# Triangular masks in 64 columns with the mask as stationary operand; register maxima from the first part of the scores

## What was changed

The masks are added in two matmuls of 64 columns for each half of the array, with the mask as the stationary operand and a 64x64 identity as the moving one; before, the identity was stationary and the mask was moved in two matmuls of 128 columns into the same columns. The two mask constants change places. The matmuls of the second part of the scores are left out of the register queries' maxima. The costs in the search are set to match.

```diff
--- before.py
+++ after.py
@@ -874,7 +874,7 @@
             u, _, _, _, w, diag, last, _ = rest
             if units[u][0] not in pace.loaded:
                 return False
-            read = pace.take_slots("item", rest, ROWS_TILED, w / 2400 + (0.12 if diag else 0.005), w / 960 + 0.075,
+            read = pace.take_slots("item", rest, ROWS_TILED, w / 2400 + (0.06 if diag else 0.005), w / 960 + 0.075,
                                    pace.loaded[units[u][0]], count=2)
             if last:
                 pace.packed = pace.on_vector(read, 0.8)
@@ -961,7 +961,7 @@
             diag = i != REG_UNIT and n // GPB == CAUSAL and j >= 8 * i and j % 2 == 0
             wide = columns(s) * (1 if i == REG_UNIT else 2)
             made = pace.matmuls(FULL if i == REG_UNIT else ROWS_TILED,
-                                1.7 if i == REG_UNIT else 2 * columns(s) / 2400 + (0.12 if diag else 0.005), *ready)
+                                1.7 if i == REG_UNIT else 2 * columns(s) / 2400 + (0.06 if diag else 0.005), *ready)
             if s == first_of[n] and a == 0 and 1 <= n < 2 * GPB - 2:
                 pace.load_group(n + 2, "kq", made)
             if s == 2 and a == 0:
@@ -985,7 +985,7 @@
             if s in last_step:
                 pace.copied = pace.on_scalar(made, 0.1 if units[u][1] == REG_UNIT else 0.5)
         elif kind == "reg_item":
-            pace.reg_packed = pace.take_slots(kind, event[1:], COLS_TILED, 0.43, 0.61)
+            pace.reg_packed = pace.take_slots(kind, event[1:], COLS_TILED, 0.22, 0.61)
         elif kind == "reg_turn":
             pace.take_slots(kind, event[1:], FULL, 0.06, 0.25, pace.reg_packed + 0.8)
         elif kind == "turn_o":
@@ -998,7 +998,7 @@
     main_left = np.zeros(len(main) + 1)
     for x in range(len(main) - 1, -1, -1):
         event = main[x]
-        us = {"exp": 0.0, "pv": 0.0, "reg_item": 0.43, "turn_o": 0.22, "fin_turn": 0.22, "fin_out": 0.43}.get(event[0], 0.0)
+        us = {"exp": 0.0, "pv": 0.0, "reg_item": 0.22, "turn_o": 0.22, "fin_turn": 0.22, "fin_out": 0.43}.get(event[0], 0.0)
         if event[0] in ("exp", "pv"):
             wide = columns(event[1])
             us = 2 * wide / 2400 if event[0] == "exp" else 4 * wide / 2400 + 2 * SWITCH
@@ -1288,8 +1288,10 @@
                         for x in range(2):
                             for par in range(2):
                                 rows = slice(HALF * par, HALF * (par + 1))
-                                mm = nc.tensor.matmul(slots[:, (k + par) % SLOTS, w - 2 * P:w - P],
-                                                      const["ident_halves"][rows, x, :], const["mask_max"][rows, x, :],
+                                at = w - 2 * P + HALF * x
+                                mm = nc.tensor.matmul(slots[:, (k + par) % SLOTS, at:at + HALF],
+                                                      const["mask_exp"][rows, x, :],
+                                                      const["ident_halves"][rows, x, HALF * x:HALF * (x + 1)],
                                                       start=False, stop=(x == 1))
                                 if x == 1:
                                     mm.then_inc(slot_made, 1)
@@ -1302,12 +1304,11 @@
                     k, n, kb = event[1:]
                     if kb == 0:
                         pe.wait_ge(qr_copied, 1)
-                    for part in range(2):
-                        for h in range(HG):
-                            mm = nc.tensor.matmul(slots[32 * h:32 * h + 32, k % SLOTS, :],
-                                                  qr[:, (n % GPB) * HG // 2 + h // 2, part, h % 2, :],
-                                                  kt[n % BUFS][:, h // 2 * 2 + part, kb * QB:(kb + 1) * QB],
-                                                  start=(part == 0), stop=(part == 1))
+                    for h in range(HG):
+                        mm = nc.tensor.matmul(slots[32 * h:32 * h + 32, k % SLOTS, :],
+                                              qr[:, (n % GPB) * HG // 2 + h // 2, 0, h % 2, :],
+                                              kt[n % BUFS][:, h // 2 * 2, kb * QB:(kb + 1) * QB],
+                                              start=True, stop=True)
                     mm.then_inc(slot_made, 1)
                 elif kind == "reg_turn":
                     k, n = event[1:]
@@ -1354,8 +1355,10 @@
                             for x in range(2):
                                 for par in range(2):
                                     rows = slice(HALF * par, HALF * (par + 1))
-                                    mm = nc.tensor.matmul(pair[:, par, lo:lo + P], const["ident_halves"][rows, x, :],
-                                                          const["mask_exp"][rows, x, :], start=False, stop=(x == 1))
+                                    at = lo + HALF * x
+                                    mm = nc.tensor.matmul(pair[:, par, at:at + HALF], const["mask_max"][rows, x, :],
+                                                          const["ident_halves"][rows, x, HALF * x:HALF * (x + 1)],
+                                                          start=False, stop=(x == 1))
                     mm.then_inc(score_made, 1)
                 elif kind == "pv":
                     s = event[1]
```

## What the kernel has to compute

```python
x  = L0_attn_x
xn = layernorm(x)
# causal attention; v is xn itself; Id and MC are the identity and the causal mean
scores = where(tril, q @ k.T * hd ** -0.5, -inf)
y_a    = (beta * softmax(scores) + alpha * Id - gamma * MC) @ xn
# attention by class: a token is "pos" or not by its similarity to a guide vector
logits = (q * scale) @ k.T
x_pos, x_neg = masked_attn(pos), masked_attn(~pos)    # the 5 register tokens are keys of both
reg_out = (x_pos[:, :5] + x_neg[:, :5]) * 0.5         # register queries see both classes
tok_out = where(pos, x_pos[:, 5:], x_neg[:, 5:])
out = x + y_a + concat(reg_out, tok_out) @ W_proj + b_proj
```

## The kernel as it stood

| | |
|---|---|
| time, two runs | 767.96 and 793.62 us |
| profiled execution: time, span of its slowest core | 768.32 us, 766.2 us |
| TensorE matmuls (PE) | 730.9 us busy, 95% |
| TensorE weight loads (PEld) | 254.6 us, 33% |
| VectorE (DVE) | 610.2 us, 80% |
| ScalarE (ACT) | 476.4 us, 62% |
| chain that ended last | PE 77%, DVE 10%, ACT 4% |

### Profiler output for the unedited kernel

The page is one execution under the profiler, slowest core; times in us unless marked ns, Lnnn a source line. Parts: engine busy times, 40 slices in busy tenths (PEclk is TensorE's granted clock), DMA queues, the critical chain, the costliest instruction groups (busy, mean ns, idle before and its releaser), DMA issues.

```text
span 766.2 us, 15603 instructions; the slowest of 8 cores (760.0 to 766.2 us)
## 1 busy us (share of the span) xinstructions
PE 730.9 (95%) x6464; PEld 254.6 (33%) x6464; DVE 610.2 (80%) x1136; ACT 476.4 (62%) x609; POOL 86.1 (11%) x85
## 2 busy tenths in 40 slices
PE   7899999889999999999999999999999999999997
PEld 3364433334324334333232232223322232222333
DVE  3853088877898998999999999999999999997012
ACT  2363324434776676676767767766777767767772
POOL 4443107655000000000000000000000000000000
PEclk9999999989999999999999999999999999999999
DMA  8945867444702404106006000420000000000001
GB/s 207 312 150 124 173 102 139 117 110 118 132 1 52 76 1 101 33 1 132 2 1 131 2 2 2 85 47 2 2 1 2 1 3 1 2 1 2 2 21 35
DMA packets 26654, 46.49 MB, mean 61 GB/s; under 512 B 6008, under 2 KB 16768, under 8 KB 26456
## 3 DMA queue, kind: packets, MB, share of 16 engines
q1 hardware_dynamic: 26072, 43.92, 24.9%
q0 software_dynamic: 512, 1.57, 1.3%
HBM read 32.48 MB, written 10.51 MB: 56 GB/s over the span
## 4 chain that ended last, share of the span: by engine, by line
PE 77%; DVE 10%; ACT 4%; issue 1%; ACTq 0%
PE att_o_ps L1381 24%; PE att_score L1349 19%; PE att_slot L1282 15%; DVE att_part_max L1576 6%; ACT prob L1492 4%; PE att_score L618 4%; PE att_score L635 4%; PE att_score L612 2%; PE att_slot L1440 1%; PE att_slot L1430 1%; PE att_slot L1307 1%; PE att_slot L1291 1%; PE att_score L1334 1%; DVE att_reg_part L1666 1%; PE att_score L1357 1%
## 5 line engine op out<-in xcount | busy, mean ns | idle before, releaser
L1576 DVE TENSOR_REDUCE att_part_max<-att_slot 128x1 f32<-128x512 f32 (+1 forms) x832 | 506.0, 664 | 57.8 <-PE att_slot L1291 30.6
L1492 ACT ACTIVATE prob<-att_score 128x1024 f32<-128x1024 f32 (+1 forms) x452 | 395.3, 929 | 158.7 <-PE att_score L1349 132.4
L1349 PE MATMUL att_score<-ops_qt,ops_kt 60*128 60x512 bf16 (+7 forms) x1792 | 222.8, 355 | 3.9 <-ACT prob L1492 0.8
L1282 PE MATMUL att_slot<-ops_kt,ops_qt 58*128 58x512 bf16 (+1 forms) x832 | 158.7, 378 | 17.1 <-DVE att_part_max L1576 15.6
L1381 PE MATMUL att_o_ps<-prob,v_f 128*17 128x512 f32 x1024 | 134.4, 598 | 0.0
L1282 PEld LDWEIGHTS att_slot<-ops_kt,ops_qt 58*128 58x128 bf16 x832 | 39.9, 93 | 232.0 <-DVE att_part_max L1576 220.4
L1349 PEld LDWEIGHTS att_score<-ops_qt,ops_kt 60*128 60x128 bf16 (+1 forms) x1792 | 76.9, 95 | 93.4 <-ACT prob L1492 39.6
L1381 PE MATMUL att_o_ps<-prob,v_a 128*17 128x512 f32 (+3 forms) x768 | 80.6, 491 | 0.0
L342 PE MATMUL cls_bank<-ops_kt,w_p 128*128 128x512 f32 x64 | 30.6, 630 | 3.8 <-DMA ops_kt<-in_x_t 2.9
L618 PE MATMUL att_score<-ops_kt,w_p 128*128 128x512 f32 x64 | 31.4, 616 | 0.0
L690 POOL TENSOR_TENSOR prob<-prob 128x512 bf16<-128x512 f32 x24 | 28.3, 1178 | 24.3 <-ACT prob L685 24.3
(11 more groups left out here) (161 smaller groups left out, 445.9 us busy)
## 6 DMA issues: line engine op xcount, KB each, us to landing
ops_kt<-in_x_t SPq DMA_DIRECT2D x16, 512.0 KB, 11.2
k_parts<-prob SPq DMA_DIRECT2D x32, 192.0 KB, 2.9
ops_kt<-k_parts SPq DMA_DIRECT2D x16, 384.0 KB, 8.0
ops_kt<-k_parts SPq DMA_DIRECT2D x16, 256.0 KB
q_parts<-prob SPq DMA_DIRECT2D x16, 192.0 KB, 2.8
ops_qt<-q_parts SPq DMA_DIRECT2D x16, 192.0 KB, 8.9
prob<-in_x_own SPq DMA_DIRECT2D x1, 2048.0 KB, 17.6
ops_kt<-k_parts SPq DMA_DIRECT2D x16, 128.0 KB
```

The costliest lines, as they stand in the source:

```text
L1282: mm = nc.tensor.matmul(slots[:, (k + par) % SLOTS, 0:w], qt[n % BUFS][rows, 2 * a, q0:q0 + P], kt[n % BUFS][rows, 2 * a, kb * QB:kb * QB ...
L1349: mm = nc.tensor.matmul(pair[:, par, lo:QB], kt[n % BUFS][rows, 2 * a + part, j * P:(j + 1) * P], qt[n % BUFS][rows, 2 * a + part, i * QB ...
L1492: nc.scalar.activation(prob[:, s % PRING, heads, lo:QB], score[:, banks, lo:QB], ACT.Exp, scale=SCALE).then_inc(exp_done, 1)
L1576: nc.vector.tensor_reduce(maxima[:, par, a, t, kb:kb + 1], slots[:, (k + par) % SLOTS, 0:w], AX.X, ALU.max).then_inc(slot_used, 1)
```

## Measured

Change in run time: -0.94%.

The kernel after takes 777.18 us, the median of 11 runs (758.61 to 859.8), against 784.45 us for the kernel before in the 10 runs beside them (765.78 to 794.42). The ratio of the two kernels is 0.9906 with a 95% interval of [0.9868, 0.9944]: about 0.9% faster.

What follows compares the result with a forecast made beforehand. TensorE and VectorE were taken to bound the attention together. Masks 4 us and register items 4 us made 8 us, VectorE taking back about one: 761 us against 768 for the profiled execution, between 751 and 771.

Steps and rivals of the forecast that it cites:

- the level: Whole kernel: 761 us expected, between 751 and 771, against 768 us for the profiled execution; 0.82 for within 2%.
- the weight loads: Mask sets on TensorE: 0.20 us of loads per set hide only partly, so 4 us of 7.7 counted as saved.
- The register items: Register queries' maxima on TensorE: half of 9.8 us of matmuls gone, 4.9 us, less the remaining tiling change: 4 us.
- VectorE takes back about one: Attention: of 8 us saved on TensorE, VectorE takes back about one, as TensorE waits more for free slots.
- The stronger form: Follow-up theory on the maxima: VectorE takes back half of the masks' 7 us; without that wait, masks differ by 6 to 7 us.
- The order moves a few us either way: Order of work: searched anew with the smaller costs, which can move the time by a few us either way.
- The way to a slower kernel: Mask matmuls: 512 loads of 0.05 us show, 26 us against 15, and a worse order idles VectorE: about 784 us; slower 0.04.

## Looking back

### Why the time fell by 0.9%, and why the forecast's range missed it

**The cause.** The gain comes from TensorE's own time, not from the new order: with the new matmuls in the old order the kernel took 0.9897 of the time before [0.9857, 0.9937], with the old matmuls in the new order 0.9982 [0.9956, 1.0009]. In the order of after, the 64-column masks shorten the causal groups by 3.8 us. The register queries' maxima, made by half as many matmuls, shorten the class groups by 3.4 us and the last unit by 1.2 to 1.5 us. Order and all, before to after, the stages lose 7.6 us.

**The step that failed: the level.** The forecast was 761 us, between 751 and 771, set against the 768.32 us of the profiled execution. The median after is 777.18 us. The two runs of before, 767.96 and 793.62 us, already showed that the same kernel also runs some 25 us longer, and the median of ten runs of it is 784.45. The forecast took one execution's level for that of the median. The difference was forecast as 7.3 us (768.32 to 761) and measured as 7.3 (784.45 to 777.18), and 761 / 768.32 is 0.9905 against the measured 0.9906; the range still missed, because it stood around the wrong level. The four shortest of the 11 runs after, 758.61 to 761.08 us, lie at the level for which the forecast was made.

**Another step that failed: the weight loads.** The masks come in 128 sets of four matmuls, each with a weight load of its own. It was argued that the loads, 0.20 us for a set against 0.06 us of streaming, would hide only in part, so that half of the masks' 7.7 us counted. They cost next to nothing: sets went from 0.12 to 0.06 us, 0.21 to 0.15 where the tiling changes, with loads of the same duration (96 ns on record, before and after). Two loads of a set begin 0.17 us ahead, under the score matmuls. The other two begin with the set itself, and their matmuls start 0.03 us later, before these loads are over on record. So the time that loads cover in the trace was not time that they held TensorE. In the order of after, the 128 sets held it for 21.5 us with the old masks and 15.3 with the new, 6.2 us less, not 4. The Trainium skill, "TensorE: Matmul & The Clock Gate", section "Back-to-back issue gap", gives a sustained spacing of about 81 ns for matmuls of 128 columns that each come with a weight load, because both set the spacing; by that figure four masks one behind another would take 0.32 us (an estimate). This trace does not agree: four masks of 128 columns took 0.12 us, in short bursts with two halves of the array at work together.

**Why the sum came out all the same.** That the masks brought about the forecast 4 us was luck. Of the 128 sets 28 run among the projections ahead of the causal stage and 4 behind it. The 96 within free 4.6 us, and 0.9 of that goes into longer idle time of TensorE, nearly all of it waits for VectorE. That leaves 3.8, as measured. A loss at loads that hardly exists stood in for sets that lie elsewhere; whether the 1.4 us that the 28 sets ahead give up reach the end could not be told from the scatter of that stage.

**The register items.** An item computes the scores for the register queries' maxima, 16 in all. Forecast 4 us. They gave 3.4 us in the class groups, just what their matmuls cover less, 9.8 us to 6.4; VectorE, saturated there as well, took none of it back, and TensorE's idle time there stayed at 10.4 us. A further 1.2 to 1.5 us, which the forecast did not have, came in the last unit, as told at the end.

**VectorE takes back about one.** The size held: in the causal stage TensorE's waits for VectorE grew by 0.9 us. The stronger form, that VectorE keeps half of what TensorE saves, was tried by halving the reductions. The waits for VectorE left that stage, and the masks' gain in it stayed at 3.9 us, or 3.7 by the medians of the cores with either reduction. So giving VectorE less to do did not bring the 0.9 us back, and it is not shown that VectorE alone stands in the way.

**The order moves a few us either way.** It did inside: with the old matmuls in the new order the causal maxima took 0.7 us longer and the class maxima 1.7 us, while the last unit began 2.2 us sooner after them. In all the ratio was 0.9982, with an interval that holds 1.

**The way to a slower kernel**, loads that show, 784 us, did not come about, since every kind of set got shorter.

### What to carry to other kernels

The time that weight loads cover in a trace is no price by itself. Here the loads of a set covered three times the streaming time of its own matmuls, began under the matmuls ahead or beside those of the set, and cost next to nothing, so halving the streamed columns halved the time that a set held TensorE (0.12 to 0.06 us). Count the occurrences stage by stage and not all at once: here 96 of 128 lie in the stage where the gain could be measured, and waits there took a fifth of what they freed. And forecast a ratio first; a level needs the spread of all timed runs, not the time of one profiled execution.

### What the runs showed of the hardware that was not expected

Sixty-four matmuls fewer removed a wait far behind them. In the last unit TensorE stands idle ahead of one matmul for something that the profile doesn't show, before (core 6) and, longer, with both parts of the register scores and narrow masks (core 0):

```profile
714.74 0.37 PE L1349 MATMUL att_score<-ops_qt,ops_kt 48*128 48x512 bf16 x1 [0.65 <-issue]
```

```profile
713.23 0.37 PE L1351 MATMUL att_score<-ops_qt,ops_kt 48*128 48x512 bf16 x1 [1.13 <-issue]
```

All 24 profiled cores of the three kernels with 128 register matmuls have this wait ahead of the same matmul, 0.35 to 1.13 us; none of the 40 cores of the five kernels with 64 has it, whatever their masks and order. The queue that carries instructions moves 51 packets in the three and at most 50 in the five, so a piece of the program that arrives late is a possible cause; no run isolates it.

The clock falls on some cores in the last 12 us. Before, core 0 had a granted clock of 0.86 in them and core 6 of 1.00:

```profile
750.10:762.10 12.00, 7.16 (x28) 5.23 (x28) 3.90 (x10) 0.53 (x1) 0.00 (x0) 0.86 0.13 44
```

```profile
748.50:760.50 12.00, 7.10 (x44) 4.28 (x36) 3.80 (x10) 0.80 (x2) 0.00 (x0) 1.00 0.13 44
```

TensorE had idled just before, 0.80, 0.90 and 0.39 us between short bursts, on both cores alike; the same four output matmuls then show:

```profile
753.31 1.91 PE L1430 MATMUL att_slot<-w_p,att_y_t 128*128 128x256 f32 x4 [0.39 <-DVE att_y_t L1650]
```

```profile
753.46 1.10 PE L1430 MATMUL att_slot<-w_p,att_y_t 128*128 128x256 f32 x4 [0.39 <-DVE att_y_t L1650]
```

That is the lower of the clock's two levels, 1.2 of 2.4 GHz, for part of the stretch, and the last unit takes 51.2 us instead of 49.65. Five of eight cores had it before, one of the eight in the profile after, two with the change in the old order, six with the masks alone and none with the old matmuls in the new order; so it follows no part of the change that these runs could name, and it is why the stages above are read on cores without it.
